# Two spectral convolution layers on one core: the factors of the normalisation in a PSUM bank, the sign change behind the product, the halving on ScalarE

## The edit

The factors `rs0` (layer 0) and `rs1` (layer 1) are also written to a PSUM bank, and VectorE's products read them there. GpSimd no longer multiplies the spectrum by `nrs0`; it waits for VectorE's product and multiplies its line 2 by -1. ScalarE, not VectorE, halves the ky = 0 modes. GpSimd, not VectorE, clears the buffers of layer 1's first weights, in the forward's end, where SyncE now also loads those weights (`load_v`); the later clearing on GpSimd is in two parts. The first loads of the ring are in four pieces each.

```diff
@@ SyncE, end of the forward stage
                     load_weights(sp, half, first_rows(half))
+                sp.wait_ge(wl_clear, 2)
+                load_v(sp, 0)
+                for n, kx, ky in ((0, 0, R_DISC), (1, R_DISC, 0), (2, -R_DISC, 0)):
+                    sp.dma_start(ws[C * n:C * n + C, :, n, :],
+                                 v[start[kx] + ky].rearrange("r i o -> i r o")).then_inc(ws_in, 16)
+                load_v(sp, 1)
@@ GpSimd, end of the forward stage
+                for wh in range(2):
+                    pool.wait_ge(x_measured[wh], B)
+                nc.gpsimd.memset(work_mem[:, 2 * WL:4 * WL], 0.0).then_inc(wl_clear, 1)
+                nc.gpsimd.memset(rest, 0.0).then_inc(wl_clear, 1)
@@ GpSimd, negate(g, half)
-                    pool.wait_ge(y_ready[2 * half + 1], g + 1)
-                    for kh in range(2):
-                        last = nc.gpsimd.tensor_tensor(
-                            xn[half][:, 16 * kh:16 * kh + 16, 0, :],
-                            spec[:, :, 2 * g + half, 32 * kh + 16:32 * kh + 32].rearrange("p b y -> p y b"),
-                            nrs0[:, None, :].to_broadcast([P, 16, B]), ALU.mult)
-                    last.then_inc(xn_neg[half], 1)
+                    pool.wait_ge(xn_pos[half], g + 1)
+                    nc.gpsimd.tensor_tensor(xn[half][:, :, 0, :], xn[half][:, :, 2, :],
+                                            cst("minus")[:, :, None].to_broadcast([P, 32, B]), ALU.mult).then_inc(xn_neg[half], 1)
@@ GpSimd, behind the last step
-                keep(NGX - 1, 0)
-                for hk in range(4):
-                    pool.wait_ge(wo_ready[hk], 2 * NGX)
-                nc.gpsimd.memset(work_mem[:, 0:2 * WL], 0.0).then_inc(wl_clear, 1)
+                for half in range(2):
+                    if half == 1:
+                        keep(NGX - 1, 0)
+                    for kh in range(2):
+                        pool.wait_ge(wo_ready[2 * half + kh], 2 * NGX)
+                    nc.gpsimd.memset(work_mem[:, WL * half:WL * half + WL], 0.0).then_inc(wl_clear, 1)
                 keep(NGX - 1, 1)
...
+                def load_first(s, src):
+                    for q in range(4):
+                        cols = slice(1024 * q, 1024 * q + 1024)
+                        pool.dma_start(ring[s][:, cols], src[:, cols]).then_inc(xd_in[s], 16)
                 for t in range(2):
-                    pool.dma_start(ring[t], x_p[0, 0, t]).then_inc(xd_in[t], 16)
+                    load_first(t, x_p[0, 0, t])
@@ SyncE, middle stage
-                sp.wait_ge(wl_clear, 1)
-                load_v(0)
-                load_w(1)
-                load_v(1)
-                load_w(2)
...
-                with sp.Fori(3, NGX) as g:
+                with sp.Fori(1, NGX) as g:
                     load_w(g)
@@ ScalarE
+                def halve(lo, hi):
+                    for half in range(2):
+                        act.wait_ge(y_saved[2 * half], hi + 1)
+                    slots = slice(2 * lo, 2 * hi)
+                    nc.scalar.mul(y_half.rearrange("p (s b r) -> p s b r", s=SLOTS, b=B)[:, slots],
+                                  spec[:, :, slots, 0:32:16].rearrange("p b s r -> p s b r"), 0.5).then_inc(y_halved, 1)
@@ VectorE
+                rs0_bank, rs1_bank = bank(3)[:, 0:B], bank(6)[:, 0:B]
+                linked(dve, nc.vector.tensor_copy(rs0_bank, rs0))
@@ VectorE, normalise(g, half); inputs(n, g) likewise with rs1_bank
-                            rs0[:, None, None, :].to_broadcast([P, 2, 16, B]), ALU.mult)
+                            rs0_bank[:, None, None, :].to_broadcast([P, 2, 16, B]), ALU.mult)
@@ VectorE, zero_modes(lo, hi)
-                    for half in range(2):
-                        dve.wait_ge(y_saved[2 * half], hi + 1)
-                    linked(dve, nc.vector.tensor_scalar(old, y_of, 0.5, None, ALU.mult))
+                    dve.wait_ge(y_halved, 1 if lo == 0 else hi - NGX + 4)
@@ VectorE, first step
-                linked(dve, nc.vector.memset(rest, 0.0))
-                nc.vector.memset(work_mem[:, 2 * WL:4 * WL], 0.0).then_inc(wl_clear, 1)
```

More of the change, by code:

```diff
@@ L340, in spectral_layers @@
         dve_step = sem("dve_step")
+        y_halved = sem("y_halved")
         wl_clear = sem("wl_clear")
@@ L431, in load_weights, with load_v @@
                              w_dram[half][row]).then_inc(w_in[half], 16)
+        start = disc_start()
+        def load_v(sp, n):
+            for blk, half, m0, cnt in disc_runs(NGX - 1 - n, start):
+                sp.dma_start(wl[n % 4][C * blk:C * blk + C, half, 0:cnt, :, blk % 2, :].rearrange("p y r o -> p (y r) o"),
+                             v[m0:m0 + cnt].rearrange("m r i o -> i (m r) o")).then_inc(wl_in[n % 4], 16)
         def first_rows(half):
@@ L723, in _ @@
                 nc.vector.tensor_scalar(nrs0, rs0, -1.0, None, ALU.mult).then_inc(rs0_ready, 1)
-        start = disc_start()
         pairs_of = spec_mem[:, :].rearrange("p (a b n) -> p a b n", a=2, b=B // 2)
@@ L831, in _ @@
                     pool.wait_ge(wl_in[n], 16 * len(disc_runs(NGX - 1 - n, start)))
+                def load_first(s, src):
+                    for q in range(4):
+                        cols = slice(1024 * q, 1024 * q + 1024)
+                        pool.dma_start(ring[s][:, cols], src[:, cols]).then_inc(xd_in[s], 16)
                 for t in range(2):
-                    pool.dma_start(ring[t], x_p[0, 0, t]).then_inc(xd_in[t], 16)
+                    load_first(t, x_p[0, 0, t])
                 pool.wait_ge(xs_ready, 1)
-                pool.dma_start(ring[2], x_p[B // 2, 0, 0]).then_inc(xd_in[2], 16)
+                load_first(2, x_p[B // 2, 0, 0])
                 pool.wait_ge(q_summed, 1)
@@ L844, in _ @@
                             pool.wait_ge(xl_pos[k], NGX // 2)
-                        pool.dma_start(ring[3], x_p[B // 2, 0, 1]).then_inc(xd_in[3], 16)
+                        load_first(3, x_p[B // 2, 0, 1])
                     stage(pool, 0, (j,))
@@ L859, in load_w @@
                         load_weights(sp, half, [(q, g + 8 * q if half == 0 else g * -1 + (32 - 8 * q)) for q in range(NQ)])
[L861 to L864, removed]
-                sp.wait_ge(wl_clear, 1)
-                load_v(0)
-                load_w(1)
-                load_v(1)
-                load_w(2)
-                for n, kx, ky in ((0, 0, R_DISC), (1, R_DISC, 0), (2, -R_DISC, 0)):
-                    sp.dma_start(ws[C * n:C * n + C, :, n, :],
-                                 v[start[kx] + ky].rearrange("r i o -> i r o")).then_inc(ws_in, 16)
-                with sp.Fori(3, NGX) as g:
+                with sp.Fori(1, NGX) as g:
                     load_w(g)
-                sp.wait_ge(wl_clear, 2)
-                load_v(2)
-                load_v(3)
+                for n in (2, 3):
+                    sp.wait_ge(wl_clear, n + 1)
+                    load_v(sp, n)
                 for n in range(4, NGX):
                     sp.wait_ge(yl_ready[n % 2], n // 2 - 1)
-                    load_v(n)
+                    load_v(sp, n)
             @block.tensor
@@ L966, in order, with save @@
                             nc.scalar.mul(wo_o[half][:, 32 * kh:32 * kh + 32, v, :], src, cst(own)).then_inc(wo_ready[hk], 1)
-                def save(g, half):
-                    for kh in range(2):
+                def save(g, half, parts=(0, 1)):
+                    for kh in parts:
                         hk = 2 * half + kh
@@ L974, in save, with body @@
                                        bank(4 + hk).rearrange("p (n b) -> p b n", b=B)).then_inc(y_saved[hk], 1)
-                def body(g, more):
+                def body(g):
                     order(g, 1)
                     save(g, 0)
-                    if more:
-                        order(g + 1, 0)
+                    order(g + 1, 0)
                     save(g, 1)
-                order(0, 0)
-                with act.Fori(0, NGX - 1) as g:
-                    body(g, True)
-                body(NGX - 1, False)
+                def halve(lo, hi):
[4 more added lines that the diff above has]
+                                  spec[:, :, slots, 0:32:16].rearrange("p b s r -> p s b r"), 0.5).then_inc(y_halved, 1)
+                order(0, 0)
+                with act.Fori(0, NGX - 3) as g:
+                    body(g)
+                halve(0, NGX - 3)
+                body(NGX - 3)
+                halve(NGX - 3, NGX - 2)
+                body(NGX - 2)
+                halve(NGX - 2, NGX - 1)
+                order(NGX - 1, 1)
+                save(NGX - 1, 0)
+                save(NGX - 1, 1, (0,))
+                halve(NGX - 1, NGX)
+                save(NGX - 1, 1, (1,))
                 act.wait_ge(var1_ready, 1)
@@ L1209, in _ @@
                 linked(dve, nc.vector.reciprocal(rcp1, sd1))
+                for hk in (2, 3):
+                    dve.wait_ge(y_saved[hk], NGX + 1)
```

(7 more changed lines are left out.)

## What the kernel has to compute

```python
# x: (16, 256, 256, 32) f32
def layer0(x):                                  # w1, w2: complex (32, 32, 32, 32)
    x_ft = rfftn(gn(x), axes=(1, 2))
    out_ft[:, :32, :32]  = einsum('bxyi,ioxy->bxyo', x_ft[:, :32, :32], w1)
    out_ft[:, -32:, :32] = einsum('bxyi,ioxy->bxyo', x_ft[:, -32:, :32], w2)
    return x + irfftn(out_ft)
def layer1(x):                                  # modes within kx^2 + ky^2 <= 16^2
    y[:, idx0, idx1] = einsum('bfi,fio->bfo', rfft2(gn(x))[:, idx0, idx1], w_re + 1j * w_im)
    return x + irfft2(y)
```

## Baseline

| | |
|---|---|
| median of 3 runs | 1322.47 us (1322.34 to 1324.29) |
| profiled execution | 1321.9 us, span 1320.4 us |
| busy over the span | TensorE 1221.0, VectorE 845.0, ScalarE 497.1, GpSimd 493.9 us |
| 490 to 530 us (four steps) | TensorE 30.51, VectorE 39.82, ScalarE 28.04, GpSimd 19.76 us busy, granted clock 0.96, DMA share 0.59 |
| 800 to 1320 us | TensorE 505.25, VectorE 255.60 us busy, DMA share 1.00, 421 GB/s |
| ScalarE, weight copies L966 | 48 of 2066 ns |

### Profiler output for the unedited kernel

One profiled execution on the slowest core, in us unless ns is written; L12 is line 12 of the kernel. 1 busy time (PEld: TensorE's weight loads), 2 busy tenths in 40 slices (PEclk: granted clock), 3 DMA queues, 4 the chain that ended last, 5 costly groups with the idle time before them and its releaser, 6 DMA issues. The chain is left out here.

```text
span 1320.4 us, 31742 instructions
## 1 busy us (share of the span) xinstructions
PE 1221.0 (92%) x13232; PEld 760.6 (58%) x13232; DVE 845.0 (64%) x1063; ACT 497.1 (38%) x773; POOL 493.9 (37%) x475
## 2 busy tenths in 40 slices
PE   4999999999999777875889999999999999999995
PEld 2565666666565677874865545555554555555442
DVE  5787776877776679999654455544545544455544
ACT  1444444444444576652123323243242323414220
POOL 6877777777774454443120111120111102111000
PEclk9999999999999799988989999999999999999998
DMA  9889898888887275642728999999999999999998
GB/s 367 345 328 334 326 338 331 345 310 338 343 306 191 54 131 97 114 75 60 215 112 302 385 418 426 421 428 424 423 421 427 420 428 424 426 427 426 420 428 368
DMA packets 149135, 426.02 MB, mean 323 GB/s; under 512 B 98432, under 2 KB 98560, under 8 KB 132656
## 3 DMA queue, kind: packets, MB, share of 16 engines
q1 hardware_dynamic: 139280, 288.71, 59.3%
q0 software_dynamic: 9760, 135.88, 25.1%
HBM read 290.35 MB, written 134.22 MB: 322 GB/s over the span
## 5 line engine op out<-in xcount | busy, mean ns | idle before, releaser
L1358 PE MATMUL ps<-work_mem,ct 128*128 128x512 f32 x1024 | 478.6, 606 | 5.7 <-DVE right_mem L1422 2.6
L687 DVE BATCH_NORM_STATS2 right_mem<-work_mem 128x512 f32 (+1 forms) x512 | 307.0, 679 | 103.7 <-DMA work_mem<-x 103.1
L1422 DVE TENSOR_TENSOR right_mem<-ps,right_mem 128x1024 f32<-128x1024 f32 x128 | 156.5, 1224 | 222.6 <-PE ps L1358 161.6
L1358 PEld LDWEIGHTS ps<-work_mem,ct 128*128 128x128 f32 x1024 | 182.6, 190 | 196.1 <-issue 142.5
L1385 ACT COPY work_mem<-ps 128x512 f32<-128x512 f32 x248 | 133.6, 589 | 355.8 <-PE ps L1343 355.8
L519 PE MATMUL ps<-work_mem,ct 128*32 128x512 f32 x1024 | 247.7, 604 | 0.0
L1422 DVE TENSOR_TENSOR left_mem<-ps,left_mem 128x1024 f32<-128x1024 f32 x128 | 156.7, 1225 | 91.7 <-PE ps L1358 85.1
L1343 PEld LDWEIGHTS ps<-ct,work_mem 64*128 64x128 f32 x2048 | 125.4, 189 | 93.5 <-issue 93.3
L477 POOL TENSOR_TENSOR right_mem<-work_mem 128x1024 f32<-128x1024 f32 x64 | 153.1, 2392 | 67.5 <-PE ps L527 44.6
L906 PE MATMUL ps<-work_mem,left_mem 64*64 64x64 f32 (+1 forms) x4096 | 134.6, 230 | 39.3 <-DVE work_mem L1028 29.8
L477 POOL TENSOR_TENSOR ct<-work_mem 128x1024 f32<-128x1024 f32 x64 | 153.3, 2396 | 36.8 <-PE ps L527 36.7
(11 more groups left out here) (137 smaller groups left out, 1181.2 us busy)
## 6 DMA issues: line engine op xcount, KB each, us to landing
work_mem<-x SPq DMA_DIRECT2D x128, 1024.0 KB, 9.1
left_mem<-x POOLq DMA_DIRECT2D x32, 2048.0 KB, 14.9
right_mem<-x POOLq DMA_DIRECT2D x31, 2048.0 KB, 15.0
out<-right_mem SPq DMA_DIRECT2D x31, 2048.0 KB, 13.2
out<-left_mem SPq DMA_DIRECT2D x30, 2048.0 KB, 15.3
work_mem<-w SPq DMA_DIRECT2D x64, 256.0 KB, 4.7
work_mem<-v SPq DMA_DIRECT2D x40, 64.0 KB, 2.3
out<-left_mem SPq DMA_DIRECT2D x4, 512.0 KB, 3.7
```

The lines of the kernel that those rows point to most:

```text
L687: last = nc.vector.bn_stats(bn[:, 4 * i + 2 * k + wh, 6 * g:6 * g + 6], xr[:, 2 * wh:2 * wh + 2, :, CG * g:CG * g + CG])
L1358: last = nc.tensor.matmul(bank(2 * (e % 2) + d), bh[:, P * t:P * t + P], uu[:, 1024 * j + 512 * d:1024 * j + 512 * d + 512], start=True, s ...
L1422: nc.vector.tensor_tensor(piece, bank(2 * (e % 2), 2), piece, ALU.add).then_inc(y_taken[e % 2], 1)
```

## Forecast, written ahead of the run

VectorE bounds the middle stage before, TensorE after, at about 7.9 us a step. Savings of 29, about 8 and about 5 us, less 3 to 5, make about 38: 1285 us predicted, range 1275 to 1301.

## Timing with the edit

Run time went down by 2.9%.

The changed kernel takes 1285.34 us (median of 4 runs, 1282.71 to 1288.0), against 1323.38 us before (4 runs): a ratio of 0.9713, with a 95% interval of 0.9688 to 0.9737. The profiled execution took 1286.62 us, its span 1284.8 us. VectorE is busy for 789.2 us instead of 845.0, TensorE for 1214.4 instead of 1221.0.

What follows compares the result with a forecast made beforehand.

Steps and rivals of the forecast that it cites:

- The step's limit: Middle stage: VectorE's 10.03 us a step falls to about 6.2, so TensorE sets about 7.9 us a step.
- The operand's place: VectorE's product: it waits for GpSimd only with both operands in SBUF; factors in a bank cut 6.05 us to about 2.
- a longer chain: Middle stage: the sign change behind the product takes about 1.3 us; GpSimd's 7.2 us chain stays just inside TensorE's 7.66.
- the way to a slower kernel that was named: Bank operand doesn't free the product, sign change adds behind 6 us, steps 10.5 us, time 1330 us; slower: 0.03.
- The halving on ScalarE: ky = 0 work: a halving of 4.53 us and two like it move off VectorE to ScalarE.
- a term of 8 us: Halvings off VectorE, and the remaining ky = 0 work partly hidden behind TensorE, together save about 8 us.
- Settled steps: Middle stage: 14 settled steps save 2.1 us each, 29 us.
- The queueing of the second weights: Second weights no longer queue behind the clearing and v, saving about 5 us.
- The 3 to 5 us that were to be given back: Cost of the longer chain and of v loads in the forward's end: some 3 to 5 us.

## Afterwards

### Why the prediction was right in its time and only half right in its reason

**The main cause.** The kernel became 38 us faster mainly because in the middle stage VectorE's product, and the first instructions of its ky = 0 work, no longer wait for GpSimd, and the part that carries this is the order: GpSimd's sign change waits for VectorE's product instead of starting beside it with a product of its own. Made alone on the kernel before, with the factors left in SBUF, this brought the product from 6.05 to 2.08 us and the kernel from 1324.08 to 1291.82 us, 32 of the 38. The earlier clearing and loading of layer 1's first weights is about the rest: with these as before, the changed kernel took 5.5 us more. With the order alone taken out of the changed kernel it took 7.9 us more and not 32, because the factors in a PSUM bank then keep the product at 2.08 us; what waited again was the ky = 0 work.

**The step's limit: right.** It was said that VectorE sets 10.03 us a step, that its product of 6.05 us would fall to about 2, and that TensorE would then set about 7.9. The product takes 2.07 us, the eight settled steps from the fifth product to the thirteenth take 60.64 us (7.58 each) instead of 80.25, and VectorE waits for TensorE.

**The operand's place: the step that failed.** The prediction held that VectorE waits for GpSimd only where both operands lie in SBUF, and that the factors in a bank should end that. For the product this is true: with the bank alone it took 2.09 us in the middle of GpSimd's work, and the kernel 1298.25 us. The "only" is not: the halving of the ky = 0 modes reads one tensor and waited as well, 4.53 us against 0.46 without GpSimd's work beside it. And in the kernel as changed the bank gives nothing that can be measured: with the factors put back in SBUF the product took 2.08 us and the kernel 1286.04 us against 1285.34. The prediction read the sign change behind the product only as a longer chain, 1.3 us to be paid. It is 1.04 us, hidden behind TensorE in all settled steps, and because it waits, GpSimd's long instructions no longer stand beside the product. The same reading spoils the way to a slower kernel that was named: without the bank's effect steps do not grow to 10.5 us, they stay at 7.6.

**The halving on ScalarE: a right size with a wrong owner.** The 4.53 us of a halving of 320 elements were taken as work to be moved, and with two like it made most of a term of 8 us. They were the same wait for GpSimd. With the halving back on VectorE, in the new order, it took 0.46 us and the kernel 1286.18 us. Conversely, with the halving on ScalarE but GpSimd's own product back in place, the next instruction of the ky = 0 work took 4.48 us instead of 0.49, and the second one 4.22 instead of 0.22: moving one instruction hands the wait to the next.

**The sum.** Settled steps and ky = 0 work were put at 29 + 8 = 37 us and gave 19.6 + 12.9 = 32.5 on the span: a settled step saves 2.45 us instead of 2.1, but only eight of them settle, not 14. Behind the first `zero_modes` TensorE waits 4.32 us for the sign change, and the 512 matmuls behind that pause take 2.57 us longer than the 512 before it, with the granted clock at 0.50 until 559 us; the prediction had no term for either. The queueing of the second weights was put at 5 us; the steps up to the fifth product gained 5.4, and with the clearing and the loads as before the kernel took 5.5 us more, and ScalarE's wait of 4.28 us for the weights was back. The 3 to 5 us that were to be given back show as 1.2 in layer 1; 2.5 us of forward that came out longer lie ahead of anything the change does, and the inverse gained 1.4 that no term named. So the gains were put about 4 us high (42 against 37.9), the costs in the middle stage 2 to 4 us high, and the gain at the product was put down to the bank. That 1285 was met to 0.3 us is luck in part: the two errors cancel, and single runs of the changed kernel spread over 5 us.

**The rule behind it.** The Trainium skill, SBUF — State Buffer, SBUF: two separate sides, says that VectorE and GpSimd contend for one shared pair of ports, that the pair is "an exclusive lock, not a bandwidth split", and that VectorE wants it with two SBUF inputs (against a GpSimd instruction that reads SBUF) or in a two-port mode. The traces agree on the product: 6.05 us against 2.09 with one input in PSUM. The halving has a single tensor input and takes 4.53 us beside GpSimd's work and 0.46 without; by the page it would have to run in a two-port mode, and no run here shows in which mode it ran.

### What to carry to other kernels

When an instruction takes three times its free time, look at what the other engine does beside it, and count every instruction of that stretch which could be the next to wait, before moving one. An order that keeps the two engines apart helped the product and most of the others at once; taking one operand out of SBUF helped one instruction. Where a change has two cures for one wait, try each alone and take out each: their gains alone (32 us for the order, 26 for the bank) don't add, and beside the order the bank was worth 0.7 us, which is within the noise.

### What the runs showed of the hardware

In the settled steps VectorE did not get its turn between two GpSimd instructions. Beside the product of 6.05 us GpSimd ran a product in two instructions and a copy without a gap, from 480.80 to 484.91 us, and VectorE's two instructions ended 1.75 us later, at 486.66; one of the two took 5.12 us, the other 1.01. With the bank alone, a halving that began 0.12 us before GpSimd's product ended only behind the copy that followed it, 0.30 us after. So in these rows the wait is as long as the other engine's unbroken run, not one instruction.

It is no rule. In the first step of the kernel before, the same instructions took turns:

```profile
441.86 3.16 DVE L1028 TENSOR_TENSOR work_mem<-spec_mem,small 128x512 f32<-128x512 f32 x2
```
```profile
441.79 2.40 POOL L788 TENSOR_TENSOR work_mem<-spec_mem,small 128x256 f32<-128x256 f32 x2 [21.96 <-PEq L887]
444.15 3.14 POOL L780 TENSOR_TENSOR left_mem<-work_mem,ct 128x1024 f32<-128x1024 f32 x1
```

VectorE's product ended at 445.02 us, 2.27 us before GpSimd's copy, and each of the three rows is 0.7 to 1.2 us longer than alone (1.95, 1.68 and 2.46 us). What decides between the two cases no run here shows.

GpSimd can wait as well. With the factors back in SBUF in the changed kernel, its copy of 0.23 us took 1.14 us beside the first of VectorE's two product instructions; in the second step of the kernel before, its product of 1.68 us took 5.79 beside VectorE's clearing and product.
